# One group of a cross layer moved from split to whole precision, with POOL's low parts written in place

**Profile.** The page is one execution under the profiler, slowest core; times in us unless marked ns, Lnnn a source line. Parts: engine busy times, 40 slices in busy tenths (PEclk is TensorE's granted clock), DMA queues, the critical chain, the costliest instruction groups (busy, mean ns, idle before and its releaser), DMA issues.

```text
span 531.6 us, 5642 instructions
## 1 busy us (share of the span) xinstructions
PE 488.4 (92%) x1674; PEld 311.5 (59%) x1674; DVE 437.2 (82%) x405; ACT 288.3 (54%) x329; POOL 429.3 (81%) x276
## 2 busy tenths in 40 slices
PE   0669769999999999999999999999999999999997
PEld 0225445757575656666575757566665767674656
DVE  0473689898989989898989898998989899984750
ACT  2052348384765657474838466564747384844441
POOL 6888579999898989898999989898989586761660
PEclk9998979999999999999999999999999999999999
DMA  6678707263554627181725446362718161200000
GB/s 217 231 268 315 298 10 280 77 230 132 167 196 142 223 100 262 30 300 35 278 84 191 170 143 219 133 229 79 284 19 299 47 260 76 63 24 1 0 0 1
DMA packets 24056, 81.26 MB, mean 153 GB/s; under 512 B 4931, under 2 KB 16835, under 8 KB 19942
## 3 DMA queue, kind: packets, MB, share of 16 engines
q1 hardware_dynamic: 19942, 79.98, 41.6%
q0 software_dynamic: 4096, 1.06, 2.0%
HBM read 76.30 MB, written 4.72 MB: 152 GB/s over the span
## 4 chain that ended last, share of the span: by engine, by line
POOL 47%; PE 25%; issue 23%; DMA 2%; ACT 1%; DVE 0%; POOLq 0%; SPq 0%; DVEq 0%
POOL low_S L391 26%; POOL emb L381 21%; PE y L699 3%; PE y L709 3%; PE y L711 3%; PE y L710 3%; DMA x_still<-scratch 2%; PE side L671 2%; PE side L699 2%; PE side L709 2%; PE side L711 2%; PE side L710 2%; PE side L772 2%; PE side L739 1%; PE side L737 1%
## 5 line engine op out<-in xcount | busy, mean ns | idle before, releaser
L391 POOL TENSOR_TENSOR low_S<-rough,high_S 128x1024 fp32r<-128x1024 f32 x128 | 302.6, 2392 | 48.1 <-ACT high_S L582 47.8
L381 POOL DMA_INDIRECT emb<-in_tables,rows_sb x128 | 124.2, 970 | 37.0 <-issue 36.0
L582 ACT ACTIVATE high_S<-rough 128x1024 fp32r<-128x1024 f32 x128 | 133.9, 1055 | 35.0 <-DVE rough L469 32.9
L477 DVE TENSOR_TENSOR low_D<-rough_d,high_D 128x1024 fp32r<-128x1024 f32 x64 | 78.2, 1222 | 39.7 <-ACT high_D L582 39.1
L582 ACT ACTIVATE high_D<-rough_d 128x1024 fp32r<-128x1024 f32 x64 | 65.7, 1027 | 34.0 <-PE side L711 26.1
L469 DVE TENSOR_TENSOR rough<-x_rot,side 128x1024 f32<-128x1024 f32 x64 | 77.5, 1211 | 8.1 <-ACT side L551 8.1
L469 DVE TENSOR_TENSOR rough<-x_rot,h 128x1024 f32<-128x1024 f32 x64 | 77.4, 1210 | 1.3 <-ACT h L551 1.3
L709 PE MATMUL y<-high_S,w_high 128*128 128x512 f32 x136 | 56.6, 416 | 13.0 <-POOL low_S L391 13.0
L551 ACT ACTIVATE kept<-side,cb_sb 64x512 f32<-64x512 f32 x31 | 21.2, 683 | 85.5 <-PE side L711 85.1
L709 PE MATMUL side<-high_S,w_high 128*128 128x512 f32 x120 | 59.4, 495 | 7.7 <-POOL low_S L391 7.7
L699 PE MATMUL y<-prod,wp_sb 128*128 128x512 f32 x136 | 64.2, 594 | 0.5 <-DVE prod L469 0.5
(11 more groups left out here) (66 smaller groups left out, 682.8 us busy)
## 6 DMA issues: line engine op xcount, KB each, us to landing
x_rot<-scratch SPq DMA_DIRECT2D x15, 2560.0 KB, 9.4
x_rot<-scratch SPq DMA_DIRECT2D x15, 1536.0 KB, 6.3
x_still<-scratch SPq DMA_DIRECT2D x64, 64.0 KB, 3.6
scratch<-emb SPq DMA_DIRECT2D x16, 192.0 KB, 8.8
emb<-in_tables,rows_sb POOLq DMA_INDIRECT x128, 2.6
x_rot<-scratch SPq DMA_DIRECT2D x1, 2048.0 KB, 11.2
x_rot<-in_w_split SPq DMA_DIRECT2D x1, 1536.0 KB, 8.9
x_rot<-scratch SPq DMA_DIRECT2D x2, 768.0 KB, 5.4
```

The costliest lines, as they stand in the source:

```text
L381: nc.gpsimd.indirect_dma_start(out=emb[:, k, j, :], out_offset=None, in_=tables, in_offset=bass.IndirectOffsetOnAxis(ap=rows_sb[:, k, j:j ...
L391: nc.gpsimd.tensor_tensor(low["S"][:, at, :, :], rough[:, slot("rough S", layer, g), :, :], high["S"][:, at, :, :].bitcast(F32), ALU.subtr ...
L477: nc.vector.tensor_tensor(low["D"][:, at, :, :], rough_d[:, :, :], high["D"][:, at, :, :].bitcast(F32), ALU.subtract).then_inc(s_low["D"][ ...
L582: nc.scalar.activation(high[kind][:, slot(f"parts {kind}", layer, g), :, :], src, ACT.Copy).then_inc(s_high[layer], 1)
```

**Starting point.**

| what | value |
|---|---|
| median of three runs | 534.33 us |
| the profiled execution's own time | 533.41 us |
| its span in the trace | 531.6 us |
| PE busy | 488.4 us (92%) |
| DVE busy | 437.2 us (82%) |
| POOL busy | 429.3 us (81%) |
| ACT busy | 288.3 us (54%) |
| POOL low_S (L391) | x128, mean 2392 ns |
| POOL look-ups (L381) | x128, mean 970 ns |
| PE waits for low_S before L709 | 13.0 us (y) and 7.7 us (side) |

**Computes.**

```python
e = jnp.stack([tbl_f[ids[:, f]] for f in 32 fields], axis=1)      # 512 x 32 x 16
x0 = h = e
for i in range(3):
    z = (x0[:, :, None, :] * h[:, None, :, :]).reshape(B, F * G, E)
    y = relu(einsum('oc,bce->boe', W[i], z) + b[i][None, :, None])   # 128 rows
    x_keep, h = (y[:, :64], y[:, 64:]) if i != 2 else (y, y)
    xs.append(x_keep)
z = sum(concatenate(xs, axis=1), axis=2)                           # 512 x 256
h = relu(concatenate([z, dense_ctx], axis=1) @ W_top1 + b_top1)
h = relu(h @ W_top2 + b_top2)
y = h @ W_top3
```

**Change tried.** One S group of layer 2 (the last, g = 7) becomes a P group, and layer 2's order on TensorE changes with it. So a step has 7 S groups, 5 P groups and 4 D groups, where it had 8, 4 and 4. The low parts of S groups are written over the rough products they come from; the S rings hold seven groups; DVE, before it makes an S product, waits for TensorE's use of the place's last group, and ACT waits no more for S. Where P's ring of three no longer divides its users, the places go by the step's number. The scratch for dynamic DMA becomes 8192.

```diff
-KINDS = ["SPSDSSDP", "SPDSPSDS"]
-USE = [[1, 0, 3, 2, 4, 7, 5, 6], [1, 2, 0, 3, 4, 6, 5, 7]]
+KINDS = ["SPSDSSDP", "SPDSPSDP"]
+USE = [[1, 0, 3, 2, 4, 7, 5, 6], [1, 2, 0, 4, 3, 7, 6, 5]]
...
-        "rough S": 4,
+        "rough S": 7,
         "rough D": 1,
-        "parts S": 4,
+        "parts S": 7,
...
-def slot(buf, layer, g):
-    return TAKEN[buf[-1]].index((layer, g)) % RING[buf]
+def slot(buf, k, layer, g):
+    return (len(TAKEN[buf[-1]]) * (k % SLOTS) + TAKEN[buf[-1]].index((layer, g))) % RING[buf]
...
+        low_s = nc.alloc_sbuf_tensor_at("low_S", [P, RING["parts S"], GT, C], F32R,
+                                        offset=nc.sbuf_base - 4 * RING["rough S"] * GT * C)
         high = {kind: sb(f"high_{kind}", [P, RING[f"parts {kind}"], GT, C], F32R) for kind in "SD"}
-        low = {kind: sb(f"low_{kind}", [P, RING[f"parts {kind}"], GT, C], F32R) for kind in "SD"}
+        low = {"S": low_s, "D": sb("low_D", [P, RING["parts D"], GT, C], F32R)}
...
-                last = last_user(buf, s, edge, layer, g)
-                if last and kind == "P":
+                last = last_user(buf, s, k, edge, layer, g)
+                if last and kind in "PS":
                     dve.wait_ge(s_used[last[1]], used(*last))
                 elif last:
...
-            def round_high(s, edge, layer, g):
+            def round_high(s, k, edge, layer, g):
                 kind = kind_of(layer, g)
-                last = last_user(f"parts {kind}", s, edge, layer, g)
-                if last:
+                last = last_user(f"parts {kind}", s, k, edge, layer, g)
+                if last and kind == "D":
                     act.wait_ge(s_used[last[1]], used(*last))
...
-    nc = bacc.Bacc("TRN2", target_bir_lowering=False, num_devices=1)
+    nc = bacc.Bacc("TRN2", target_bir_lowering=False, num_devices=1, dynamic_dma_scratch_size=8192)
```

More of the change, by code:

```diff
@@ L76 @@
 RING = {"P": 3,
-        "rough S": 4,
+        "rough S": 7,
         "rough D": 1,
-        "parts S": 4,
+        "parts S": 7,
         "parts D": 1}
 assert all(sorted(order) == list(range(NG)) for order in USE)
-assert all(len(TAKEN[buf[-1]]) % n == 0 for buf, n in RING.items())
 EARLY = 3
@@ L88 @@
 assert (STEPS - 8) % SLOTS == 0
+assert RING["rough S"] == RING["parts S"]
 PART = 6
@@ L103, in kind_of, with last_user @@
     return KINDS[layer][g]
-def slot(buf, layer, g):
-    return TAKEN[buf[-1]].index((layer, g)) % RING[buf]
-def last_user(buf, s, edge, layer, g):
-    order, ring = TAKEN[buf[-1]], RING[buf]
+def slot(buf, k, layer, g):
+    return (len(TAKEN[buf[-1]]) * (k % SLOTS) + TAKEN[buf[-1]].index((layer, g))) % RING[buf]
+def last_user(buf, s, k, edge, layer, g):
+    order = TAKEN[buf[-1]]
     n = order.index((layer, g))
     while True:
-        n -= ring
+        n -= 1
         back, (l, j) = -(n // len(order)), order[n % len(order)]
+        if slot(buf, k - back, l, j) != slot(buf, k, layer, g):
+            continue
         if edge is None or 0 <= edge - back - l < CHUNKS:
@@ L384, in look_up, with take_low @@
                     ).then_inc(s_gather[k], 16)
-            def take_low(c, layer, g):
-                at = slot("parts S", layer, g)
+            def take_low(c, k, layer, g):
+                at = slot("parts S", k, layer, g)
                 pool.wait_ge(s_high[layer], high_done(c, layer, g))
-                nc.gpsimd.tensor_tensor(low["S"][:, at, :, :], rough[:, slot("rough S", layer, g), :, :],
+                nc.gpsimd.tensor_tensor(low["S"][:, at, :, :], rough[:, slot("rough S", k, layer, g), :, :],
                                         high["S"][:, at, :, :].bitcast(F32), ALU.subtract).then_inc(s_low["S"][layer], 1)
@@ L404, in step @@
                             pool.wait_ge(s_rows, c + 1)
-                        take_low(s, 0, g)
+                        take_low(s, k, 0, g)
                 if ahead:
@@ L409, in step @@
                     for g in [g for l, g in OF["S"] if l == 1]:
-                        take_low(s - 1, 1, g)
+                        take_low(s - 1, k, 1, g)
             pool.wait_ge(s_ids, 16)
@@ L444, in layer0 @@
                         dve.wait_ge(s_start[g], 16 * (1 if g else Q + 1))
-                    last = last_user("P", c - 1, edge, -1, g)
+                    last = last_user("P", c - 1, k - 1, edge, -1, g)
                     if last:
                         dve.wait_ge(s_used[last[1]], used(*last))
-                    nc.vector.tensor_tensor(prod[:, slot("P", -1, g), :, :], x_rot[:, k, GT * g:GT * g + GT, :],
+                    nc.vector.tensor_tensor(prod[:, slot("P", k - 1, -1, g), :, :], x_rot[:, k, GT * g:GT * g + GT, :],
                                             twice(near), ALU.mult).then_inc(s_made0, 1)
@@ L460, in make @@
                 buf = {"P": "P", "S": "rough S", "D": "rough D"}[kind]
-                dst = {"P": prod, "S": rough}[kind][:, slot(buf, layer, g), :, :] if kind != "D" else rough_d[:, :, :]
-                last = last_user(buf, s, edge, layer, g)
-                if last and kind == "P":
+                dst = {"P": prod, "S": rough}[kind][:, slot(buf, k, layer, g), :, :] if kind != "D" else rough_d[:, :, :]
+                last = last_user(buf, s, k, edge, layer, g)
+                if last and kind in "PS":
                     dve.wait_ge(s_used[last[1]], used(*last))
@@ L470, in make, with take_low @@
                                         twice(h[layer][:, :]), ALU.mult).then_inc(s_made[layer], 1)
-            def take_low(c, layer, g):
-                at = slot("parts D", layer, g)
+            def take_low(c, k, layer, g):
+                at = slot("parts D", k, layer, g)
                 dve.wait_ge(s_high[layer], high_done(c, layer, g))
@@ L506, in step @@
                         if g and kind_of(0, g - 1) == "D":
-                            take_low(s, 0, g - 1)
+                            take_low(s, k, 0, g - 1)
                         if g == 5 and edge == 1:
@@ L520, in step @@
                     if g and kind_of(1, g - 1) == "D":
-                        take_low(s - 1, 1, g - 1)
+                        take_low(s - 1, k, 1, g - 1)
                     if g == SUM1_AFTER:
@@ L570, in layer0 @@
                 hand_on(c, 0, first)
-            def round_high(s, edge, layer, g):
+            def round_high(s, k, edge, layer, g):
                 kind = kind_of(layer, g)
-                last = last_user(f"parts {kind}", s, edge, layer, g)
-                if last:
+                last = last_user(f"parts {kind}", s, k, edge, layer, g)
+                if last and kind == "D":
                     act.wait_ge(s_used[last[1]], used(*last))
                 act.wait_ge(s_made[layer], made(s - layer, layer, g))
-                src = rough[:, slot("rough S", layer, g), :, :] if kind == "S" else rough_d[:, :, :]
-                nc.scalar.activation(high[kind][:, slot(f"parts {kind}", layer, g), :, :], src,
+                src = rough[:, slot("rough S", k, layer, g), :, :] if kind == "S" else rough_d[:, :, :]
+                nc.scalar.activation(high[kind][:, slot(f"parts {kind}", k, layer, g), :, :], src,
                                      ACT.Copy).then_inc(s_high[layer], 1)
@@ L613, in step @@
                             keep(0, 1, True)
-                        round_high(s, edge, 0, g)
+                        round_high(s, k, edge, 0, g)
                         if n == (len(groups) - 1 if edge == 0 else NEAR_AFTER) and (edge is None or s + 1 < CHUNKS):
@@ L633, in step @@
                         keep(s + 1, 0, False)
-                    round_high(s, edge, 1, g)
+                    round_high(s, k, edge, 1, g)
                     if edge == LAST_STEP - 1 and KEEP1_AFTER <= n < KEEP1_AFTER + 2:
@@ L644, in step @@
                         for g in split1[:EARLY]:
-                            round_high(s + 1, None if edge is None else edge + 1, 0, g)
+                            round_high(s + 1, k + 1, None if edge is None else edge + 1, 0, g)
                 act.wait_ge(s_used[1], NG * s)
@@ L662, in _, with layer0 @@
         def _(pe):
-            def layer0(c, first):
+            def layer0(c, k, first):
                 if not first:
@@ L670, in layer0 @@
                     for t in range(GT):
-                        mm = nc.tensor.matmul(y[0][:, :], w0_sb[:, GT * g + t, :], prod[:, slot("P", -1, g), t, :],
+                        mm = nc.tensor.matmul(y[0][:, :], w0_sb[:, GT * g + t, :], prod[:, slot("P", k - 1, -1, g), t, :],
                                               start=g == 0 and t == 0, stop=False)
@@ L676, in layer0, with layer @@
                                  start=False, stop=True).then_inc(s_used[-1], 1)
-            def layer(s, l, edge, between=None, at_group=None):
+            def layer(s, k, l, edge, between=None, at_group=None):
                 c = s - l
@@ L699, in layer @@
                             mm = nc.tensor.matmul(total, wp_sb[:, OF["P"].index((l, g)), t, :],
```

(16 more changed lines are left out.)

**Effect.** New time over old: 0.9867, so faster.

| | before | after |
|---|---|---|
| median | 534.69 us (four runs, 533.82 to 535.85) | 527.64 us (four runs, 526.73 to 528.21) |
| ratio after / before | | 0.9867, 95% interval 0.9847 to 0.9888 |
| profiled execution's own time, its span | 533.41 us, 531.6 us | 528.16 us, 526.2 us |

A forecast was written before the change was run, and what follows sets the result against it. POOL was taken to pace the steady steps at 28.90 us, PE at 28.0 us afterwards. About 11 steps gave -10 us, the last paced step -1, the end +1.5: 534.3 - 9.5 = 524.8 us, range 521.5 to 529.5.

The forecast's parts named there:

- That POOL paced the steps and TensorE would after: Steady steps: POOL, never idle, sets 28.90 us before; after the change PE needs 28.0 us and becomes the pace.
- TensorE's own need before: Steady steps: PE loses about 1.2 us of each step to POOL and alone would need 27.7 us.
- POOL at 26.5 us after the change: Steady steps: one take of 2.37 us less brings POOL's step from 28.9 to 26.5 us.
- DVE's own work: Steady steps: same count of operations, some 2.1 us of waiting a step, so 26.8 us of work, which fits.
- The gain of a step: Steady steps paced by POOL: 0.9 us gained in each.
- the price of a whole-precision group in place of a split one: PE, layer 2: one whole-precision group replaces a split one and costs 0.3 us more a step.
- The paced stretch: From 85 us to the last look-ups near 400 us: about 11 steps, -10 us; the last paced step about 1 us more.
- The end: Last steps, no look-ups on POOL and PE already full: five layer-2 passes add 0.3 us each, +1.5 us.
- The start: Before 85 us: the sum has no term for it.
- The other side: Wait moves to D's single buffer or scratch-delayed look-ups; 16 passes at 0.3 us give about 539 us; slower 0.07.
- The ring of seven: S rings: every S group gets its own place, free one step later, far from any wait.

**Why the prediction was right, and where its sum was off.**

**The main cause.** The kernel became 7.05 us faster (534.69 to 527.64 us) because POOL lost one of the eight subtractions of 2.37 us that it did in each step, one for the low part of each S group. Before, POOL was occupied without a gap and set a step of 28.90 us; TensorE waited for low parts, and its layer 2 took 12.95 us. After, TensorE sets the pace at 28.07 us a step and waits for no low part in the steady steps; its layer 2 takes 12.08 us although it has one more whole-precision group. Two runs show it from both sides: with the swapped group and its order alone, old rings and old scratch kept, the kernel took 527.33 us; with the whole change and two subtractions (2.65 us together) that nobody uses given back to POOL in each step, it took 539.62 us and the wait for low parts returned. The swapped group was not run with the old order of layer 2, so a part of the new order in the gain is not excluded.

**That POOL paced the steps and TensorE would after: right.** The forecast read TensorE's own need before as 27.7 us, from the 2.34 us that passed between two S groups where one lasts 1.4 us. The trace of before holds a direct check: when the look-ups are over, its step from 428.01 to 455.66 us lasts 27.65 us, and layer 2 takes 11.67 us in it. The forecast also had POOL at 26.5 us after the change, and its step of 28.06 us less its waits of 0.43 and 1.00 us gives 26.63 us. It had DVE's own work at 26.8 us, and 28.07 us less 1.2 us of waits gives 26.9 us.

**The gain of a step: slightly too large.** Forecast 0.9 us, measured 0.83 us (28.90 to 28.07; 0.81 in the mean over the paced steps). The term that was mis-sized is the price of a whole-precision group in place of a split one: 0.3 us forecast, 0.39 us measured, as the steps without a wait of TensorE show (27.65 us before, 28.04 us after, 421.09 to 449.13). The paced stretch gave back 9.75 us where about 11 us were forecast (eleven steps and the last one).

**The end: the sum came out, partly by luck.** Five layer-2 passes were to add 0.3 us each, 1.5 us; from step 13 to the end the kernel after loses 6.92 - 5.4 = 1.52 us. But only four passes lie there, at 0.38 us each; the fifth that the forecast counted, in step 12, still ran at POOL's pace before (399.07 to 428.01, 28.94 us). A count too high and a price too low cancelled.

**The start: not in the sum.** The forecast counted only from 85 us on. In the two traces the kernel after is 2.83 us late by then: 1.25 us up to step 0, where POOL's first subtraction begins at 38.24 us in place of 36.78, and the rest in step 1, where TensorE stays at 1.2 GHz for longer after a 7.5 us wait and one P group takes 3.33 us in place of 1.98. The smaller scratch does not explain it: alone it left POOL's first subtraction at 36.66 us and the time at 535.10 us (ratio 0.9996). The late first subtraction did not come again either: in the kernel with the two unused subtractions added behind layer 2's, whose start is that of the kernel after, it began at 37.09 us. Step 1 stays open. Up to the last matmul of layer 0 in that step TensorE does the same matmuls in all six kernels, but this matmul begins at 82.70, 84.21 and 84.24 us with the swapped group and at 81.41, 81.75 and 82.67 us without it. That may be the spread of single executions, which is wide: 28 of the kernel before took 532.86 to 539.74 us, and the nine with the lowest mean clock (0.977 to 0.981) took 536.20 us or more, the others (0.985 to 0.990) 536.17 us or less. Three traces on each side do not decide whether the change has a part in it.

**What the sum missed.** 2.83 - 9.75 + 1.52 gives the -5.4 us of the two traces; the medians, over four runs each, lie 7.05 us apart. Of the 2.45 us between 9.5 forecast and 7.05 measured, 1.25 us is the smaller gain of the paced steps. The other 1.2 us lies outside them; the two traces put it at the start, and no run shows its cause.

**The other side: its condition did not come about.** The slower ending needed the wait to move to D's single buffer or to the look-ups. DVE's wait for D's high parts shrank from 21.9 to 12.5 us in 300 us, so the buffer had slack for the shorter step, and look-ups with the small scratch cost POOL as much as before (0.95 us and 0.30 us of issue each).

**The ring of seven.** The forecast called its waits far from any limit. It brings no time either: with the swapped group and the old rings of four the kernel took 527.33 us, and with in-place low parts and a ring of six but the old groups 534.75 us, ratio 0.9999.

**What to carry to other kernels.**

When two engines run almost level, look for the one with no idle time in its timeline: here it set the step. Work taken off it was worth only the distance to the next engine's own need, 28.90 to 28.07 us, and not the 2.37 us that were removed. That next need could be read here without a model, from the step near the end in which POOL had no look-ups (27.65 us). Longer rings and a smaller scratch brought nothing while POOL's time set the pace; try the part that moves work alone before building the rest around it.

**What the runs showed of the hardware.**

On POOL two subtractions of 128x512 took 2.65 us from the start of the first to the end of the second, where one of 128x1024 takes 2.40 us. The two halves read other data and the second waits for the first, so some 0.25 us is the price of the split with its wait, an estimate from these rows; the step with them was 29.15 us where one take more made it 28.90 us. Writing the low parts over the rough products changed nothing in POOL's subtraction (mean 2397 ns in place, 2392 ns into a buffer of its own).

After an idle time of 6.7 to 8.3 us in step 1, TensorE's clock came back to 2.4 GHz at different times in six traces: between 74 and 76 us the granted clock was 1.00, 0.96, 0.61, 0.58, 0.50 and 0.50. Part of this is a later restart: in the same order the first matmul after the idle time began at 70.66, 70.83, 71.33, 71.10, 72.19 and 72.05 us.
